# Key-value products of a recurrent scan on GpSimd, and the decay operand in a PSUM bank

**Profile.** How to read it: one execution, slowest core, us unless ns; L and a number is a source line. 1 busy time by engine, 2 the same in 40 slices (tenths; PEclk the granted TensorE clock), 3 DMA queues, 4 the chain that set the end, 5 groups by cost and what they waited for, 6 DMA issues and landing times.

```text
span 1900.4 us, 16154 instructions
## 1 busy us (share of the span) xinstructions
PE 1592.4 (84%) x4418; PEld 627.8 (33%) x4418; DVE 1734.9 (91%) x1966; ACT 544.0 (29%) x755; POOL 218.4 (11%) x168
## 2 busy tenths in 40 slices
PE   5898797887888888986989879788888888888699
PEld 2233342333333333332333334223333333333233
DVE  5999989999899988999889997999889999899982
ACT  2032231423223321332313223142223333132231
POOL 0011101110011100110001110111001110012000
PEclk9899898998999998998989989899899889898799
DMA  7355223551345413456135523455135641455611
GB/s 296 107 141 144 74 82 104 145 145 55 89 128 146 124 44 97 124 156 207 66 106 137 145 66 95 109 142 140 44 91 131 152 113 44 108 136 146 206 44 45
DMA packets 94593, 222.16 MB, mean 117 GB/s; under 512 B 7328, under 2 KB 7840, under 8 KB 88096
## 3 DMA queue, kind: packets, MB, share of 16 engines
q1 hardware_dynamic: 80144, 190.25, 36.3%
q10 hardware_dynamic: 14400, 31.46, 5.2%
HBM read 78.03 MB, written 12.58 MB: 48 GB/s over the span
## 4 chain that ended last, share of the span: by engine, by line
DVE 46%; issue 30%; PE 20%; DMA 2%; DVEq 1%; ACT 1%; SPq 0%; POOL 0%; ACTq 0%; POOLq 0%
DVE states L658 17%; DVE ring L667 10%; DVE ring L650 7%; PE work L810 5%; PE pbonus L885 4%; PE py L885 3%; PE py L895 2%; PE work L819 1%; DVE stats L694 1%; DVE stats L761 1%; DVE xr L685 1%; DVE rt L606 1%; PE py L918 1%; DVE xres L758 1%; DMA mw<-in_maa_w 1%
## 5 line engine op out<-in xcount | busy, mean ns | idle before, releaser
L658 DVE TENSOR_TENSOR_SCAN states<-wt,srow,ring 128x512 f32<-128x512 f32 x512 | 614.5, 1260 | 0.0
L650 DVE TENSOR_TENSOR ring<-ring,kt 128x1024 f32<-128x1024 f32 x256 | 300.7, 1214 | 30.9 <-issue 30.9
L558 POOL COPY states<-srow 128x4 f32<-128x4 f32 x128 | 190.3, 1487 | 1197.7 <-DVE ring L667 1195.0
L918 PE MATMUL py<-ring,cst 128*32 128x512 f32 x1024 | 166.7, 728 | 182.8 <-DVE ring L667 182.6
L667 DVE TENSOR_TENSOR ring<-states,rt 128x1024 f32<-128x1024 f32 x256 | 298.9, 1207 | 0.0
L810 PE MATMUL work<-xa,wa 128*128 128x512 f32 x264 | 145.1, 699 | 3.1 <-DVE xa L612 3.1
L810 PE MATMUL work<-mix_v,wa 128*128 128x512 f32 x264 | 123.6, 612 | 0.2 <-DVE mix_v L612 0.2
L810 PE MATMUL work<-mix_k,wa 128*128 128x512 f32 x264 | 122.3, 606 | 0.2 <-DVE mix_k L612 0.2
L819 PE MATMUL work<-wf,ya 128*128 128x512 f32 x256 | 119.8, 617 | 0.0
L819 PE MATMUL work<-wf,kk 128*128 128x512 f32 x256 | 117.6, 603 | 0.0
L918 PEld LDWEIGHTS py<-ring,cst 128*32 128x32 f32 x1024 | 21.4, 115 | 290.4 <-DVE ring L667 266.9
(11 more groups left out here) (112 smaller groups left out, 1906.6 us busy)
## 6 DMA issues: line engine op xcount, KB each, us to landing
ring<-vt SPq DMA_DIRECT2D x512, 256.0 KB
wf<-in_weights_f SPq DMA_DIRECT2D x35, 1024.0 KB, 9.8
wa<-in_weights_a SPq DMA_DIRECT2D x12, 1024.0 KB, 12.7
mix_k<-out ACTq DMA_DIRECT2D x8, 1024.0 KB, 11.5
out<-xres ACTq DMA_DIRECT2D x8, 1024.0 KB, 4.3
xres<-out ACTq DMA_DIRECT2D x8, 1024.0 KB, 5.2
mw<-in_maa_w SPq DMA_DIRECT2D x3, 1280.0 KB, 7.6
mix_k<-in_x ACTq DMA_DIRECT2D x1, 1024.0 KB, 6.5
```

The lines of the kernel that those rows point to most:

```text
L558: nc.gpsimd.tensor_copy(states[:, :, 0], srow[:, c, VG * q:VG * q + VG]).then_inc(column_ready.sem, 1)
L650: nc.vector.tensor_tensor(part, part, kt[:, h:h + 1].broadcast_to([P, 2, T]), ALU.mult).then_inc(kv_done.sem, 1)
L658: nc.vector.tensor_tensor_scan(states[:, i, 1:], wt[:, h], ring[:, s, i], srow[:, c, VG * q + i:VG * q + i + 1], ALU.mult, ALU.add).then_i ...
L918: ins = nc.tensor.matmul(py[c % 2][Q * i:Q * (i + 1), :], cst[:, REDUCE, Q * q:Q * (q + 1)], ring[:, j % SLOTS, i], start=q == 0, stop=q = ...
```

**Starting point.**

| what | before |
|---|---|
| median of 3 runs | 1904.36 us (1902.73 to 1904.47) |
| span of the profiled execution | 1900.4 us |
| TensorE busy | 1592.4 us |
| VectorE busy | 1734.9 us |
| ScalarE busy | 544.0 us |
| GpSimd busy | 218.4 us |

**Reference program.**

```python
w = exp(-exp(w)).reshape(B, L, H, S)          # r, k, v likewise (B, L, H, S)
def step(s, inp):
    k_l, v_l, w_l, r_l = inp
    a = k_l[..., :, None] * v_l[..., None, :]
    out = einsum('bhs,bhst->bht', r_l, faaaa * a + s)   # reads the state before this token
    return a + w_l[..., None] * s, out
_, outs = scan(step, s0, seq)
# then: normalisation per head, gate, output projection
```

**Change tried.** The decay is written by ScalarE into a PSUM bank `pw`, shifted by one token, with column 0 zero. Column 0 of each ring slot holds the initial state, columns 1 to 511 the products of tokens 0 to 510, so a scan with initial value 0 leaves in column t the state before token t; the separate column of `states` goes. GpSimd copies the initial column and makes four products of 128x511, one per value, for each group; it isn't bound to the scans of the group before, only to the slot's load and to k. The bonus and the variance share one bank, which frees the bank for the decay; their matmuls wait and stand accordingly. The decay can be written only once the scans of the tile before are done.

```diff
-            def column(it, j):
+            def products(it, j):
 
                 c, q = j // GROUPS, j % GROUPS
+                slot, h = j % SLOTS, c % 2
                 if j == 0:
                     pool.wait_ge(s0_ready.sem, s0_ready.at(it, 1))
-                pool.wait_ge(rs_ready.sem, rs_ready.at(it, 2 * j))
+                if q == 0:
+                    pool.wait_ge(k_ready.sem, k_ready.at(it, c + 1))
+                pool.wait_ge(vb_in[slot].sem, vb_in[slot].at(it, (j // SLOTS + 1) * VG * 16))
                 pass_gate(pool)
-                nc.gpsimd.tensor_copy(states[:, :, 0], srow[:, c, VG * q:VG * q + VG]).then_inc(column_ready.sem, 1)
+                nc.gpsimd.tensor_copy(ring[:, slot, :, 0], srow[:, c, VG * q:VG * q + VG]).then_inc(column_ready.sem, 1)
+                for i in range(VG):
+                    nc.gpsimd.tensor_tensor(ring[:, slot, i, 1:], ring[:, slot, i, 1:], kt[:, h, 0:T - 1],
+                                            ALU.mult).then_inc(kv_done.sem, 1)
...
                 leave(it, ("w", c), wt[:, c % 2], ACT.Exp, exp_done, bias=va[:, TDECAY, c:c + 1])
+
+            def decay(of, c):
+
                 act.wait_ge(exp_done.sem, exp_done.at(of, c + 1))
-                nc.scalar.activation(wt[:, c % 2], wt[:, c % 2], ACT.Exp, scale=-1.0).then_inc(w_ready.sem, 1)
+                act.wait_ge(scan_done.sem, scan_done.at(of, VG * GROUPS * c))
+                nc.scalar.activation(pw[:, 1:], wt[:, c % 2, 0:T - 1], ACT.Exp, scale=-1.0).then_inc(w_ready.sem, 1)
+                if c == 0:
+                    nc.scalar.copy(pw[:, 0:1], zero[:]).then_inc(w_ready.sem, 1)
...
                     leave_tile(it, "r", 2, rt, r_ready)
                     leave_gate(it, 0)
 
+                    decay(it, 2)
                     raw(it, 1)
...
-                if q == 0:
-                    dve.wait_ge(k_ready.sem, k_ready.at(it, c + 1))
-                dve.wait_ge(vb_in[s].sem, vb_in[s].at(it, (j // SLOTS + 1) * VG * 16))
-                for i in range(2):
-                    part = ring[:, s, 2 * i:2 * i + 2]
-                    nc.vector.tensor_tensor(part, part, kt[:, h:h + 1].broadcast_to([P, 2, T]),
-                                            ALU.mult).then_inc(kv_done.sem, 1)
                 if q == 0:
-                    dve.wait_ge(w_ready.sem, w_ready.at(it, c + 1))
+                    dve.wait_ge(w_ready.sem, w_ready.at(it, c + 2))
                 if j > 0:
                     dve.wait_ge(rs_ready.sem, rs_ready.at(it, 2 * j))
+                if j == 0:
+                    dve.wait_ge(xr2_ready.sem, xr2_ready.at(it, 0))
+                dve.wait_ge(column_ready.sem, column_ready.at(it, j + 1))
                 for i in range(VG):
-                    dve.wait_ge(kv_done.sem, kv_done.at(it, 2 * j + i // 2 + 1))
-                    nc.vector.tensor_tensor_scan(states[:, i, 1:], wt[:, h], ring[:, s, i],
-                                                 srow[:, c, VG * q + i:VG * q + i + 1],
+                    dve.wait_ge(kv_done.sem, kv_done.at(it, VG * j + i + 1))
+                    nc.vector.tensor_tensor_scan(states[:, i], pw[:], ring[:, s, i], 0.0,
                                                  ALU.mult, ALU.add).then_inc(scan_done.sem, 1)
...
             def variance(it, c):
                 pe.wait_ge(sq_ready.sem, sq_ready.at(it, c + 1))
-                if c > 0:
-                    pe.wait_ge(yln_done.sem, yln_done.at(it, c))
-                nc.tensor.matmul(pvar[:], cst[:, HMEAN], sq[:], start=True, stop=True).then_inc(var_ready.sem, 1)
+                if c == CT - 1:
+                    pe.wait_ge(scan_done.sem, scan_done.at(it, VG * NGROUP))
+                else:
+                    pe.wait_ge(uv_ready.sem, uv_ready.at(it, c + 1))
+                nc.tensor.matmul(pvar[c][:], cst[:, HMEAN], sq[:], start=True, stop=True).then_inc(var_ready.sem, 1)
```

More of the change, by code:

```diff
@@ L111, in build @@
         ring = sb("ring", [P, SLOTS, VG, T])
-        states = sb("states", [P, VG, T + 1])
+        states = sb("states", [P, VG, T])
         rk = sb("rk", [P, T])
@@ L124, in build @@
         eps = sb("eps", [P, 1])
+        zero = sb("zero", [P, 1])
         srow = sb("srow", [P, CT, S])
@@ L136, in build @@
         xc = ya
-        sxc = states[:, :, 1:]
+        sxc = states
         xk2 = gate
@@ L143, in build @@
         py = [ctx.enter_context(nc.psum_tensor(f"py{i}", [P, 512], F32)) for i in range(2)]
-        pbonus = ctx.enter_context(nc.psum_tensor("pbonus", [P, 512], F32))
-        pvar = ctx.enter_context(nc.psum_tensor("pvar", [P, 512], F32))
-        side = [py[0], pbonus]
+        pbv = ctx.enter_context(nc.psum_tensor("pbv", [P, 512], F32))
+        pw = ctx.enter_context(nc.psum_tensor("pw", [P, 512], F32))
+        side = [py[0], pbv]
+        pvar = [pbv] * (CT - 1) + [pw]
         full = [flag(f"work_full{b}", PER_BANK[b], primed=1) for b in range(WORK)]
@@ L179, in build @@
         exp_done = flag("exp_done", CT)
-        w_ready = flag("w_ready", CT)
+        w_ready = flag("w_ready", CT + 1)
         k_ready = flag("k_ready", CT)
@@ L188, in build @@
         vb_in = [flag(f"vb_in{s}", uses[s] * VG * 16) for s in range(SLOTS)]
-        kv_done = flag("kv_done", NGROUP * 2)
+        kv_done = flag("kv_done", NGROUP * VG)
         scan_done = flag("scan_done", NGROUP * VG)
@@ L211, in build @@
         gated_done = flag("gated_done", TT)
-        last = [py[0], py[1], pbonus, pvar]
+        last = [py[0], py[1], pbv, pw]
         last_fr = flag("last_fr", TT)
@@ L267, in spread @@
             step = rows.ap[0][0]
-            return bass.AP(rows.tensor, rows.offset + (Q * (v % VG) + v // VG) * step, [[GROUPS * step, P // S], [0, S], [1, T]])
+            return bass.AP(rows.tensor, rows.offset + (Q * (v % VG) + v // VG) * step, [[GROUPS * step, P // S], [0, S], [1, T - 1]])
         block = ctx.enter_context(nc.Block())
@@ L323, in _ @@
                         for i in range(VG):
-                            sp.dma_start(ring[:, j % SLOTS, i], spread(c, VG * q + i)).then_inc(vb_in[j % SLOTS].sem, 16)
+                            sp.dma_start(ring[:, j % SLOTS, i, 1:], spread(c, VG * q + i)).then_inc(vb_in[j % SLOTS].sem, 16)
                     take(sp, it, ("fv", TT - 1))
@@ L404, in deviation @@
                     act.wait_ge(yg_ready.sem, yg_ready.at(it, c))
-                nc.scalar.activation(yn[:], pvar[:], ACT.Ln, bias=eps[:, 0:1]).then_inc(yln_done.sem, 1)
+                nc.scalar.activation(yn[:], pvar[c][:], ACT.Ln, bias=eps[:, 0:1]).then_inc(yln_done.sem, 1)
                 act.wait_ge(yln_done.sem, yln_done.at(it, c + 1))
@@ L445, in _ @@
             leave_w(None, 0, 0)
+            decay(0, 0)
             leave_tile(None, "v", 0, vt, v_ready)
@@ L459, in _ @@
                     ffn_key(it, 3)
+                    decay(it, 1)
                     raw(it, 0)
@@ L488, in _ @@
                     leave_gate(it, 2)
+                    decay(it, 3)
                     raw(it, 2)
                     square(it, 2)
+                    deviation(it, 2)
                     normalise(it + 1, 0, xn, xn)
-                    deviation(it, 2)
                     affine(it, 2)
@@ L510, in _ @@
                     leave_w(it, it + 1, 0)
+                    decay(it + 1, 0)
                     act.wait_ge(rs_ready.sem, rs_ready.at(it, 2 * NGROUP))
+                    act.wait_ge(column_ready.sem, column_ready.at(it, NGROUP))
                     nc.scalar.copy(srow[:], st0[:, bass.ds((b + 1) % B, 1)][:, 0]).then_inc(s0_ready.sem, 1)
@@ L549, in root @@
                 nc.gpsimd.tensor_tensor(offset[:, half], negmean[:, half], rstd[:, half], ALU.mult).then_inc(offset_ready[half].sem, 1)
-            def column(it, j):
+            def products(it, j):
                 c, q = j // GROUPS, j % GROUPS
+                slot, h = j % SLOTS, c % 2
                 if j == 0:
                     pool.wait_ge(s0_ready.sem, s0_ready.at(it, 1))
-                pool.wait_ge(rs_ready.sem, rs_ready.at(it, 2 * j))
+                if q == 0:
+                    pool.wait_ge(k_ready.sem, k_ready.at(it, c + 1))
+                pool.wait_ge(vb_in[slot].sem, vb_in[slot].at(it, (j // SLOTS + 1) * VG * 16))
                 pass_gate(pool)
-                nc.gpsimd.tensor_copy(states[:, :, 0], srow[:, c, VG * q:VG * q + VG]).then_inc(column_ready.sem, 1)
+                nc.gpsimd.tensor_copy(ring[:, slot, :, 0], srow[:, c, VG * q:VG * q + VG]).then_inc(column_ready.sem, 1)
+                for i in range(VG):
+                    nc.gpsimd.tensor_tensor(ring[:, slot, i, 1:], ring[:, slot, i, 1:], kt[:, h, 0:T - 1],
+                                            ALU.mult).then_inc(kv_done.sem, 1)
             root(0, 0)
             with pool.Fori(0, LAYERS * B) as it:
-                for j in range(3 * GROUPS + 1):
-                    column(it, j)
+                for j in range(NGROUP - 1):
+                    products(it, j)
```

(41 more changed lines are left out.)

**After the run.** Faster: a run takes 3.9% less time than it did.

The changed kernel takes 1829.43 us (4 runs, 1822.93 to 1835.82) against 1904.32 us (4 runs) before: ratio 0.961, interval 0.958 to 0.964. The gain is 75 us; 300.7 us of products left VectorE. The span of the profiled execution is 1834.0 us.

What follows compares the result with a forecast made beforehand. The prediction took VectorE, busy 91% of the span, to bound the scan stages, with TensorE next. 300 us minus some 90 for collisions and some 65 for TensorE, boundaries and ring gave 145 us gained: 1760 us, range 1700 to 1850.

Steps and rivals of the forecast that it cites:

- VectorE's products were on the path: Scan stages: the 256 key-value products on VectorE, 300.7 us, lie on the chain, so 300 us is the ceiling of gain.
- the decay in PSUM carries the gain: Scans: with their decay operand in PSUM they should leave GpSimd alone; no size was given.
- the limit of 1.7 us: GpSimd must make four products within a group of about 7.1 us, so 1.7 us each at most.
- My estimate from it: One GpSimd product of 511 elements, estimated from the skill's 4497 ns for 2048 elements: 1.1 to 1.3 us.
- collisions: Receptance products on VectorE beside GpSimd: 0.5 to 1 us lost per group, some 90 us over 128 groups of 0.7 us.
- the term of 65 us for TensorE, tile boundaries and the ring: Whole kernel: some 65 us taken off the gain for TensorE as next bound, stalls at tile boundaries and longer slot cycles.
- the collision term: Receptance products beside GpSimd's work: some 90 us taken off the gain, from 128 groups of 0.7 us.
- the 300 us of products taken off VectorE: Scan stages: the starting term of the sum, 300 us gained by moving VectorE's key-value products to GpSimd.
- TensorE's busy total as a bound of the whole: Whole kernel: VectorE would fall to some 1434 us, below TensorE's 1592.4 us, which is the next bound.
- the ring's cycle: Ring of three slots: its cycle gets longer; counted within the some 65 us, with no size of its own.
- the stall at the tile boundaries: Tile boundaries: decay is written only after the old tile's last scan, behind the gate's activation; may stall a few us.
- The rival: GpSimd needs over 2.4 us per product, groups take 9.8 us or more, kernel about 1950 us; chance of slower 0.11.

**Why the prediction was right in its direction and too high in its gain.**

**Outcome.** The forecast was 1760 us (1700 to 1850); measured were 1829.4 us, inside the range, with a gain of 75 us where 144 were forecast. Main cause of the outcome: the change takes 300.7 us of VectorE's work away, and three things give back 225.8 us of it. With the products left out the changed kernel takes 1694.1 us, so 300.7 - 210.2 = 90.5 us were out of reach even with free products. With a GpSimd memset in place of each product, as long as an undisturbed product but only writing, it takes 1743.3 us, so GpSimd's time between a slot's load and its scans costs 49.2 us. With the real products it takes 1829.4 us, so the collisions of VectorE and GpSimd over SBUF reads cost 86.1 us.

**Right: VectorE's products were on the path, and the decay in PSUM carries the gain.** With the decay put back into SBUF alone the kernel takes 2041.2 us, 7.3% above the kernel before. The mean scan then goes from 1208 to 1720 ns, the mean GpSimd product from 1521 to 1993 ns. An operation of VectorE with two SBUF operands and one of GpSimd that reads SBUF hold each other up.

**Right: one GpSimd product costs less than the limit of 1.7 us.** It takes 1.23 us undisturbed (4.93 us for four) and 1.52 us on average. The Trainium skill ("GPSIMD Engine Reference", Reconciling with measured numbers) gives 4497 ns for an add of two operands of 2048 elements (I had called it a product). My estimate from it, 1.1 to 1.3 us for 511 elements, agrees with the trace.

**Right in time, by a partly wrong count, and so in part by luck: collisions.** I had estimated 0.5 to 1 us per group of four values for the receptance products and about 90 us in all. The receptance products grew by 101.6 us, 0.79 us per group. I hadn't counted VectorE's other operations with two SBUF operands: four groups of them alone (`xr`, `xres`, `rk`, `ya`) grew by 44.4 us. VectorE's busy time is 155.2 us higher than when GpSimd only writes (1597.9 against 1442.7 us), yet the kernel only 86.1 us longer. Part of the delay falls into time in which scans would have waited anyway: they wait 154.0 us with writes alone and 99.7 us with the products. So a count that was too low came out near the measured 86.1 us because I took all of it as lost time. The Trainium skill ("SBUF — State Buffer", Who interferes with whom) says that VectorE with two SBUF inputs contends with a GpSimd instruction that reads SBUF, not with one that only writes it. The runs agree: the receptance product takes 1604 ns on average beside GpSimd's products and 1211 ns beside memsets.

**Wrong: the term of 65 us for TensorE, tile boundaries and the ring** (the SBUF slots that the value rows are loaded into). It was mis-sized: 90.5 + 49.2 = 139.7 us were measured for what it stood for. It is 75 us short; the collision term was 4 us too large (90 against 86.1) and the 300 us of products taken off VectorE 0.7 us too low. Together that is the gap of 70 us between the gain in the sum, 145 us, and the 75 us measured. The 90.5 us are what VectorE's lighter load cannot turn into time. Most of them lie in one place, the stage from the `rk` product of the second tile to that of the third: 38.8 us before, 38.5 to 42.3 us after, and still 38.8 us in every iteration with the products left out. There TensorE is busy for 36.5 us at the full granted clock and VectorE for 29.1. This stage should have become 9.4 us shorter in each of 8 iterations, which makes an estimated 75 us of the 90.5 us. How the rest divides among TensorE's order, ScalarE's decay and the mixes wasn't isolated. The kernel without products also has shorter scans than the kernel before, so its 210.2 us of gain aren't all due to the products.

The prediction had a part of this in front of it. In a window of 45.00 us of the kernel before, TensorE was busy for 38.15 us. The products in that window take 10.1 us by the trace (I had put 9.6), so at most 6.85 us of 10.1 could be gained there. But I took TensorE's busy total as a bound of the whole, where it has to be asked stage by stage. The profile before doesn't show the whole effect either: in the second tile's stage TensorE was busy for 33.6 us with 95 matmuls, and without products there are 106 in the changed kernel and 105 in the kernel before. When VectorE gets through the first tile's stage faster, a part of TensorE's work falls into the next one: the first stage has 79 matmuls in both kernels without products, where it had 88.

**Half right: the ring's cycle.** A fourth slot brings 26 us (1803.2 us), but it also moves products to other times and makes collisions cheaper (receptance product 1461 ns), so this isn't all cycle.

**Half right: the stall at the tile boundaries.** The stall exists: without products the scans wait 70.8 us for the decay in PSUM, 6.7 us of it in one second tile's stage. What it costs is open. The kernel before without products, which has its decay in SBUF, takes 1729.4 us, the changed one without products 1694.1 us, so the new arrangement as a whole is no loss; but part of that is shorter scans (584.1 against 615.6 us in all), and the wait alone wasn't taken away.

**The rival** in which GpSimd needs over 2.4 us per product and the kernel takes about 1950 us did not come about: the mean was 1.52 us. The kernel with the decay in SBUF shows that its condition was too strict. There a product took only 1.99 us, and the time was 2041.2 us all the same, since the scans grew as well.

**What to carry to other kernels.**

Before work is moved from VectorE to GpSimd, list every VectorE operation with two SBUF operands that will run beside it: each can be held up and can hold up GpSimd, and a PSUM bank for one operand of the longest of them can decide the sign of the change (1829 against 2041 us here). Ask stage by stage what the next engine needs: a stage in which TensorE is nearly full gives nothing back, and a lighter VectorE can push matmuls into a stage that had room before (95 became 106 here). A pair of kernels, one with the moved work left out and one with work of the same length that doesn't read, tells what part of the loss is length and what part contention.

**What the runs showed that I had not expected.**

- The scans were a little shorter in the changed kernel: 1203 ns against 1265 ns, both with products left out. The PSUM operand isn't the reason: with the decay in SBUF and GpSimd idle, four scans take 4.57 us, as with the decay in PSUM, where the kernel before takes 4.80 us. What is left is the constant initial value in place of one per partition, and the output that no longer starts one column in; which of the two did it wasn't tried.
- The small copy of the initial column fell from 1487 to 330 ns on average. Scans with two SBUF operands explain only part of it: with the decay put back into SBUF the copy takes 669 ns, and in the kernel before without products 693 ns.
- TensorE's busy time isn't a fixed amount for 4418 matmuls: 1592.4 us before, 1568.2 after, 1517.3 with the products left out, at mean granted clocks of 0.926, 0.943 and 0.980. In these three kernels the granted clock was the higher the less TensorE waited for VectorE (its reductions waited 182.6, 140.9 and 45.5 us for the receptance products). The kernel before without products waited 50.2 us there and got only 0.957, so this wait isn't all of it; which of the two drives the other wasn't tried.
- A VectorE operation with one SBUF tensor was held up too: `bonus`, 281 ns before, took 1042 ns on average beside GpSimd's products and up to 1401 ns with a memset beside it. With 8 executions it costs little here, but a list of operations with two SBUF operands would miss it.
